# Softmax denominators on four tiles of 32 columns, reciprocals once per row, spread by DMA

### What does this kernel compute?

```python
h = layernorm(x) * (1 + ca) + sa                    # 1024 x 128
q, k, v = project(h)                                # 8 heads of 64
attn = softmax(einsum('bihd,bjhd->bhij', q, k) * scale)
o = einsum('bhij,bjhd->bihd', attn, v)
y = layernorm(o @ W_out + b_out) * gamma + beta
x = x + ga * (y + h) * RSQRT2
# then: layernorm, modulation, and a top-2-of-8 routed feed-forward, added to x
```

### What was edited?

The two products of `denominators` become four, one for each head and half of the queries, each with 32 columns of ones and 256 queries, on tiles of 32 columns side by side; all four write the first 256 columns of one PSUM bank. ScalarE copies 128x256, and VectorE takes two reciprocals of 128x128 per unit, both in part 1, into `den_inv`. Four DMAs of the sync queue spread one row of each tile over the 64 partitions of its head in `rden`, issued behind the DMAs of the row maxima. In the last unit the reciprocals of unit 6 come ahead of `x2_norm(0)`, and `normalize` stays behind it. `normalize` waits for the DMAs.

```diff
-        den_sb = sb("den_sb", [P, BANK])
+        den_sb = sb("den_sb", [P, BANK // 2])
+        den_inv = sb("den_inv", [P, BANK // 2])
...
+        QT = P // 4
+        def quarter(head, half):
+            return slice((2 * head + half) * QT, (2 * head + half + 1) * QT)
+        def query_half(half):
+            return slice(half * (BANK // 2), (half + 1) * (BANK // 2))
...
 # sync queue
+            def spread(n):
+                wait(sp, inv_made, 2 * (n + 1))
+                wait(sp, o_made, n)
+                for head in range(2):
+                    for half in range(2):
+                        row = quarter(head, half).start
+                        sp.dma_start(rden[head_rows(head), query_half(half)],
+                                     den_inv[row:row + 1, :].unsqueeze(1).broadcast_to([1, DH, BANK // 2])).then_inc(rden_landed, 16)
             for n in range(1, NU):
                 maxima(n)
+                if n >= 2:
+                    spread(n - 2)
+            spread(LAST - 1)
...
 # normalize, on GpSimd and on VectorE
-                wait(pool, rden_made, (n + 1) * IT)
+                wait(pool, rden_landed, (n + 1) * 64)
...
             def den_copy(n):
                 wait(act, den_mm, n + 1)
-                wait(act, rden_made, n * IT)
-                A.copy(den_sb[:], ps_misc).then_inc(den_copied, 1)
+                wait(act, inv_made, 2 * n)
+                A.copy(den_sb[:], ps_misc[:, 0:BANK // 2]).then_inc(den_copied, 1)
...
             def reciprocal(n, i):
                 wait(dve, den_copied, n + 1)
-                if i == 0:
-                    wait(dve, o_made, n)
+                wait(dve, rden_landed, n * 64)
                 at = slice(i * P, (i + 1) * P)
-                V.reciprocal(rden[:, at], den_sb[:, at]).then_inc(rden_made, 1)
+                V.reciprocal(den_inv[:, at], den_sb[:, at]).then_inc(inv_made, 1)
...
-                if 1 <= n < LAST and part in (1, 3):
-                    reciprocal(n - 1, part - 1)
+                if 1 <= n < LAST and part == 1:
+                    reciprocal(n - 1, 0)
...
-                if 1 <= n < LAST and part in (1, 3):
-                    reciprocal(n - 1, part)
+                if 1 <= n < LAST and part == 1:
+                    reciprocal(n - 1, 1)
...
                 if (n, part) == (LAST, 0):
+                    for i in range(2):
+                        reciprocal(LAST - 1, i)
                     x2_norm(0)
-                    for k in range(IT):
-                        reciprocal(LAST - 1, k)
                     normalize(LAST - 1)
...
             def denominators(n):
                 wait(pe, *sums_before(n * JT + JT - 1))
                 for head in range(2):
-                    mm = T.matmul(ps_misc[head * DH:(head + 1) * DH, :], ones[:], prob_sum[n % 2][:, head * BANK:(head + 1) * BANK],
-                                  start=True, stop=True)
+                    for half in range(2):
+                        at = slice(head * BANK + half * (BANK // 2), head * BANK + (half + 1) * (BANK // 2))
+                        row = quarter(head, half)
+                        mm = T.matmul(ps_misc[row, 0:BANK // 2], ones[:, 0:QT], prob_sum[n % 2][:, at], start=True, stop=True,
+                                      tile_position=(0, row.start))
                 mm.then_inc(den_mm, 1)
...
                 if part == 3 and n == LAST:
-                    pe.wait_ge(rden_made, (LAST - 1) * IT + 1)
+                    pe.wait_ge(o_made, LAST)
                     for i in range(2):
                         fused(0, i)
```

More of the change, by code:

```diff
@@ L260, in build_adaln @@
             "cols_mm", "exp_done", "weighed", "summed", "late_summed"))
-        den_mm, den_copied, rden_made, o_copied, o_made, out_mm, y_added, dve_own = (sem(n) for n in (
-            "den_mm", "den_copied", "rden_made", "o_copied", "o_made", "out_mm", "y_added", "dve_own"))
+        den_mm, den_copied, inv_made, rden_landed, o_copied, o_made, out_mm, y_added, dve_own = (sem(n) for n in (
+            "den_mm", "den_copied", "inv_made", "rden_landed", "o_copied", "o_made", "out_mm", "y_added", "dve_own"))
         y_rest_made, shift_mm, y_turned, x2_made, x2b_made, xn2_made, h2_turned, h2_made, fused_mm, fused_read = (sem(n) for n in (
@@ L764, in reciprocal @@
                 wait(dve, den_copied, n + 1)
-                if i == 0:
-                    wait(dve, o_made, n)
+                wait(dve, rden_landed, n * 64)
                 at = slice(i * P, (i + 1) * P)
-                V.reciprocal(rden[:, at], den_sb[:, at]).then_inc(rden_made, 1)
+                V.reciprocal(den_inv[:, at], den_sb[:, at]).then_inc(inv_made, 1)
             def normalize(n):
                 wait(dve, o_copied, n + 1)
-                wait(dve, rden_made, (n + 1) * IT)
+                wait(dve, rden_landed, (n + 1) * 64)
                 wait(dve, out_mm, n)
```

### What does the profiler show before the change?

One profiled execution on the slowest core, in us unless ns is written; L12 is line 12 of the kernel. 1 busy time (PEld: TensorE's weight loads), 2 busy tenths in 40 slices (PEclk: granted clock), 3 DMA queues, 4 the chain that ended last, 5 costly groups with the idle time before them and its releaser, 6 DMA issues.

```text
span 232.7 us, 3286 instructions; the slowest of 8 cores (228.0 to 232.7 us)
## 1 busy us (share of the span) xinstructions
PE 213.1 (92%) x1172; PEld 112.6 (48%) x1172; DVE 169.6 (73%) x357; ACT 101.1 (43%) x135; POOL 162.1 (70%) x91
## 2 busy tenths in 40 slices
PE   7379999899999999999999899999999989999482
PEld 3177455545555454555445345544544544537151
DVE  0776687584998767766777869587867895387985
ACT  0458455644545563446335433652553356420030
POOL 4129444299869979786879779989979999970220
PEclk9979799999999999999999999999999999999978
DMA  5910000000000000000000000000000000000002
GB/s 99 241 25 0 0 4 0 0 3 2 0 0 4 0 1 3 1 0 0 3 1 0 0 3 1 1 0 4 0 0 3 2 0 0 3 0 1 0 0 90
DMA packets 5295, 2.88 MB, mean 12 GB/s; under 512 B 2920, under 2 KB 4768, under 8 KB 5280
## 3 DMA queue, kind: packets, MB, share of 16 engines
q1 hardware_dynamic: 3616, 2.55, 4.3%
q10 hardware_dynamic: 1664, 0.14, 0.6%
HBM read 2.13 MB, written 0.52 MB: 11 GB/s over the span
## 4 chain that ended last, share of the span: by engine, by line
PE 70%; DVE 16%; POOL 6%; DMA 3%; issue 2%; ACT 1%; SPq 0%; DVEq 0%; POOLq 0%; ACTq 0%
PE psum L1106 22%; PE psum L1087 14%; PE psum L1059 8%; POOL prob_sum L436 6%; DVE mx L751 5%; PE psum L1096 5%; DMA x_sb<-in_x 3%; PE psum L1120 3%; PE psum L1014 2%; PE psum L1114 2%; PE psum L1166 2%; PE psum L1031 1%; PE psum L1015 1%; PE psum L1008 1%; PE psum L1021 1%
## 5 line engine op out<-in xcount | busy, mean ns | idle before, releaser
L436 POOL TENSOR_TENSOR prob_sum<-prob_sum,probs 128x1024 f32<-128x1024 f32 x46 | 109.5, 2381 | 23.9 <-ACT probs L529 20.0
L751 DVE TENSOR_REDUCE mx<-psum 128x2 f32<-128x1024 f32 x64 | 78.0, 1222 | 31.1 <-PE psum L1059 30.4
L529 ACT ACTIVATE probs<-psum 128x1024 f32<-128x1024 f32 x64 | 62.5, 1023 | 68.7 <-PE psum L1096 68.2
L1106 PE MATMUL psum<-probs,v 128*64 128x512 f32 x256 | 62.2, 605 | 0.0
L1059 PE MATMUL psum<-k_hi,q_hi 64*128 64x512 f32 x128 | 29.5, 458 | 0.9 <-DVE mx L751 0.9
L1106 PEld LDWEIGHTS psum<-probs,v 128*64 128x64 f32 x256 | 15.4, 136 | 30.8 <-issue 24.7
L1087 PE MATMUL psum<-q_hi,k_hi 64*128 64x512 f32 x128 | 25.9, 400 | 0.4 <-DVE mx L751 0.4
L768 DVE RECIPROCAL rden<-den_sb 128x128 f32<-128x128 f32 x28 | 25.8, 934 | 0.3 <-ACT den_sb L508 0.3
L1087 PE MATMUL psum<-q_lo,k_hi 64*128 64x512 f32 x128 | 25.3, 390 | 0.0
L1087 PE MATMUL psum<-q_hi,k_lo 64*128 64x512 f32 x128 | 25.2, 389 | 0.0
L1096 PE MATMUL psum<-m_rows,minus 64*128 64x512 f32 x128 | 25.2, 388 | 0.0
(11 more groups left out here) (202 smaller groups left out, 246.3 us busy)
## 6 DMA issues: line engine op xcount, KB each, us to landing
x_sb<-in_x SPq DMA_DIRECT2D x2, 256.0 KB, 6.1
wmod_sb<-in_wmod SPq DMA_DIRECT2D x1, 384.0 KB, 7.6
w_stage<-in_w_v SPq DMA_DIRECT2D x1, 256.0 KB, 8.1
wo_sb<-in_w_out SPq DMA_DIRECT2D x1, 256.0 KB, 7.8
out<-x2b SPq DMA_DIRECT2D x2, 128.0 KB, 1.9
out<-w_stage SPq DMA_DIRECT2D x2, 128.0 KB, 1.8
m_rows<-mT SPq DMA_DIRECT2D x14, 2.0 KB
w_stage<-in_w_qk SPq DMA_DIRECT2D x1, 192.0 KB, 5.6
```

The source lines that it names most:

```text
L436: G.tensor_tensor(total, so_far, probs[(n * JT + t) % RING][:], ALU.add).then_inc(summed, 1)
L529: A.activation(probs[j % RING][:], scores(j).rearrange("p k n -> p (k n)"), ACT.Exp, scale=SCALE).then_inc(exp_done, 1)
L751: V.tensor_reduce(mx2[:, i % 2, :, i // 2], rows_banks(r), AX, ALU.max).then_inc(rows_max, 1)
L1106: mm = T.matmul(ps_o[head * DH:(head + 1) * DH, :], v[:, t, h * DH:(h + 1) * DH], probs[j % RING][:, head * BANK:(head + 1) * BANK], start ...
```

### What were the times without the change?

| | |
|---|---|
| median of three runs | 233.56 us |
| the profiled execution: time, span of the slowest core | 234.53 us, 232.7 us |
| spans of the eight cores | 228.0 to 232.7 us |
| busy share: PE, PEld, DVE, ACT, POOL | 92%, 48%, 73%, 43%, 70% |
| chain that ended last: PE, DVE, POOL, DMA | 70%, 16%, 6%, 3% |
| `rden<-den_sb` on DVE, 128x128, x28 | 25.8 us in all, 934 ns each |
| `prob_sum<-prob_sum,probs` on POOL, 128x1024, x46 | 109.5 us in all, 2381 ns each |
| the two issues of `m_rows<-mT` in unit 1 | 73.36 us, 1.19 us long |
| `oT<-o_sb,rden` on POOL, start of unit 2 | 80.92 us, 1.28 us long |

### What happened to the run time?

Run time went up by 7.1%.

The changed kernel takes 251.53 us (median of four, 250.94 to 255.57), against 234.75 us for the kernel before beside it: a ratio of 1.0705, 95% interval 1.0624 to 1.0786. It is 7% slower; 232.3 us was forecast, in a range of 230.8 to 235.2 us. The page is of core 2, with 248.6 us. In some runs cores of one die get a lower clock and take longer; the ratios and intervals leave such runs out, the medians do not.

The account below looks back on a forecast made before the run. TensorE was taken to bound the kernel from 60 to about 172 us, GpSimd's sums until 189.47 us, then TensorE until 212 us. 233.56 - 2.3 + 0.7 = 232.0 us, with doubt about full overlap 232.3 us, range 230.8 to 235.2 us.

Parts of the forecast that it names:

- four issues (0.6 us each) and a landing: they should fit: Each unit's four spreading transfers, between the maxima's issue and GpSimd's use: expected to fit in some 7 us.
- the deadline: Time for each unit's four transfers: some 7 us from the maxima's issue to GpSimd's use.
- The side by side tiles: Denominator product on TensorE: four tiles at once save about 0.38 us per unit, 2.3 us over six units.
- the forecast's own halving: Denominator product on TensorE: four tiles of 256 columns, all side by side, take half of 0.86 us, 0.43 us.
- VectorE's 13 us: Two of four reciprocals per unit dropped, about 13 us over the kernel; counted as no gain, since VectorE waits for TensorE anyway.
- ScalarE's shorter copy: ScalarE's copy of the denominators, made shorter: claimed to give nothing.
- The last unit: Reciprocals ahead of the second norm delay TensorE's transposes from 195.0 to about 195.7 us: seventh saving swallowed, 0.7 us lost.

### Why was the prediction wrong?

**The main cause.** The kernel became 7% slower (251.53 us against 234.75 us) because the four DMAs that spread the reciprocals each read one partition's 1 KB row 64 times, and the last lands 9.8 us after the first is issued, while GpSimd wanted the result after 6.4 us. GpSimd's multiplication then ran 1.7 to 4.2 us late in each of six units, and the single buffer of the attention output passed the delay to ScalarE (28.1 us of waits for the multiplication, 3.7 us before), whose next exponentials stand behind that copy, and so to TensorE. With the same DMAs but nothing waiting for them the kernel took 1.002 times the time of before (0.996 to 1.008); with the same DMAs issued some 7 us earlier 1.0013 (0.996 to 1.0065); with four source rows eight partitions apart 0.9984 (0.9933 to 1.0034).

**The step that failed: "four issues (0.6 us each) and a landing: they should fit" in some 7 us.** The issues were as said, the landing was not: it was never given a number. One DMA of 64 KB took 6.2 us in the median, 4.5 to 8.0 us, against 2.0 us where the same packets came from 64 partitions. Nothing in the trace before was like this transfer: its DMAs to `m_rows` move 2 KB, and the 128 KB stores of the output, which landed in 1.9 us, read all partitions. A size borrowed from those says nothing on 64 reads of one row. The source's rate is what counts: the four DMAs moved 256 KB in 8.3 us, at 24 to 28 GB/s but for a stretch of 1.5 us at 55 GB/s. Halving the bytes with the same number of packets cut a landing to 3.4 us; reading four neighbouring partitions instead of one did not help (274.93 us, 1.1757 times before); four rows eight apart did.

The Trainium skill, SBUF — State Buffer, § Door 1: The DMA port swizzle, has this: four neighbouring partitions share one of 16 DMA ports (with the four that lie 32 further on), and a port carries about 27 GB/s. An estimate from that page is 2.4 us for each 64 KB read from one row. This case's traces agree: 24 to 28 GB/s at both ends of the four DMAs, 25 GB/s with neighbours, and 2.6 us more for the shortest landing than with a wide source. The rows eight apart lie on four different ports by the page's formula, the four neighbours on one, and the measured times, 0.9984 and 1.1757, divide the same way. By the same formula the first two of the four DMAs (rows 0 and 32) read one port and the last two (rows 64 and 96) another, and the 55 GB/s in the middle fit that: two ports at once.

**What the prediction took the deadline to be.** It counted some 7 us from the issue of the row maxima's DMAs to GpSimd's use, which was right (72.96 us to 80.56 us in unit 1; the maxima's own two issues take 1.2 us of it, so 6.4 us are left for the spread), but said nothing of what hangs on GpSimd being late. A step that "should fit" has to be followed to its buffer: one unit's output cannot be copied out of PSUM before the last one's multiplication has read `o_sb`, and ScalarE's next exponentials come behind that copy. That is why a few microseconds of a side path became as many on the main one. With the landing in time, the middle units took 126.0 us instead of 127.3 us before; with it late, 139.0 us. So 13.0 us of the loss are the landing there.

**The side by side tiles: right, a little less than forecast.** The four tiles of 32 columns do run at once: 0.57 us instead of 0.86 us, a saving of 0.29 us per unit where 0.38 us was taken (full overlap, by the forecast's own halving, would be 0.43 us long). Over the six units that is 1.7 us, of which 1.3 us arrived in the kernels whose landing was in time.

**VectorE's 13 us and ScalarE's shorter copy: right.** The reciprocals fell from 25.8 us to 13.1 us, and nothing came of it; with the landing in time the middle is faster by no more than TensorE's own saving.

**The last unit: right in kind, too small.** 0.7 us was forecast for the reciprocals standing ahead of the second norm, whose tiles TensorE transposes. With the landing in time the way from the last denominators to the late ones grew from 19.4 us to 21.0 us (half the bytes, or rows eight apart) or 21.3 us (nothing waits). The late transposes are part of it (1.36 us long instead of 0.65 us, as they wait tile by tile). The other part was not foreseen: TensorE's `fused` products, which waited for the first reciprocal before, now wait for VectorE's multiplication, and that took 2.92 us instead of 0.82 us. The timeline of the kernel with half the bytes shows it, GpSimd first:

```profile
191.29 9.92 POOL L461 TENSOR_TENSOR prob_sum<-prob_sum,probs 128x1024 f32<-128x1024 f32 x4
201.17 1.73 POOL L438 TENSOR_TENSOR res<-xn,bc 128x512 f32<-128x512 f32 x1
...
198.84 2.92 DVE L798 TENSOR_TENSOR oT<-o_sb,rden 128x512 f32<-128x512 f32 x1 [4.49 <-PE psum L1147]
...
201.82 1.41 PE L1193 MATMUL psum<-wfb,h2T 128*128 128x168 f32 x8 [1.07 <-DVE oT L798]
```

The multiplication ends 0.6 us after GpSimd's sum has ended at about 201.2 us, and TensorE loses 1.07 us to it. Core 1 of the same execution shows how near this is to not happening:

```profile
198.44 5.43 POOL L461 TENSOR_TENSOR prob_sum<-prob_sum,probs 128x1024 f32<-128x1024 f32 x2
200.94 0.69 DVE L798 TENSOR_TENSOR oT<-o_sb,rden 128x512 f32<-128x512 f32 x1 [4.48 <-PE psum L1147]
```

There too VectorE's multiplication and one of GpSimd's sums start within 0.02 us of each other, but the multiplication takes 0.69 us and GpSimd's two sums 5.43 us instead of 4.88 us. TensorE waits for nothing, and the last unit takes 19.8 us instead of 21.0 us. So 1.2 us of the last unit's loss hang on which of two instructions goes first; both outcomes stand in the traces with half the bytes, with the wide source and with rows eight apart, on different cores.

In the changed kernel TensorE's wait was 2.27 us. VectorE sat idle 7.13 us before its multiplication, for the landing, where it idles 4.5 us anyway with the landing in time. Together the last unit's order and waits give 4.5 us on this core: about 1.6 to 1.9 us from the order, the rest from the landing.

**What the sum comes to.** Middle units 13.0 us, last unit some 2.6 to 2.9 us, both by the landing; 1.3 us gained by the tiles and 1.6 to 1.9 us lost by the new order. That makes 16.2 us (the larger landing goes with the smaller order, as both come out of the same 4.5 us), less 0.2 us for a shorter start: the 16.0 us between the two spans. The split of the last unit is of one core of each kernel; the middle units agree on all cores within 0.2 us wherever the landing is in time. Without the slow source the change is worth nothing that can be measured, neither way.

### What carries over to other kernels?

A DMA that copied one partition's row to many partitions was limited where it read. Spreading the source over four partitions eight apart (rows 0, 8, 16 and 24 of a tile) mended it, here for free, since the 32 rows of a tile all hold the same values; over four neighbours it made things worse. When work moves to a side path, write down a landing time taken from a transfer with the same source and bytes, set it against the time at which the result is used, and follow the buffer that the user frees: the slack is only what is left of that. If the slack is short, the cheapest mend may be the place of the issue in the queue; here some 7 us earlier recovered the whole loss in the middle units.

### What did the runs show of the hardware?

- Reading one partition's row 64 times: 64 KB landed in 4.5 us at best, 32 KB in 3.3 us; from 64 partitions 64 KB landed in 1.9 us at best. Four such DMAs moved 24 to 28 GB/s at their two ends and 55 GB/s for 1.5 us between, with the DMA engines 76 to 80% busy in the first 5.6 us: a high DMA share does not mean much is moved.
- Four neighbouring source partitions were slower still, 25 GB/s over 10.6 us and 12.3 us from first issue to use against 9.9 us; four partitions eight apart reached 90 GB/s in a window of 2 us.
- Eight records of 128x32 by 256 columns on four tiles took 0.57 us where four records of 128x64 by 512 columns took 0.86 us: more than two of the four tiles run at once, though not in full, which would take 0.43 us.
- VectorE's product of two SBUF operands took 0.69 to 2.92 us, always beside one of GpSimd's sums or products. Where a GpSimd sum (2.4 us) and the product started within 0.02 us of each other, either the product took 2.92 us and ended just after the sum, or it took 0.69 us and GpSimd was 0.55 us slower over two sums. The Trainium skill, SBUF — State Buffer, § Who interferes with whom, says that a VectorE instruction with two SBUF inputs contends with a GpSimd instruction that reads SBUF; by that rule, the traces agree.
- With four neighbours TensorE's granted clock, 1.00 (2.4 GHz) from 65 to 185 us in the kernel before and the changed one, fell as well, to 0.83 on the mean (partly at 1.2 GHz) from 140 to 180 us, where TensorE was busy for 33.5 of 40 us, and again from 215 to 245 us, where it was busy for 20.1 of 30 us. That run's 18% therefore holds more than the wait alone.
